# Graph attention walks: when a gather of source rows may overwrite its staging slot

## Chip, cores and metric

One core of a Trainium2 chip runs the whole program. The metric is the time of one execution on the device in microseconds, the median of several runs. PE is TensorE (matmuls), DVE VectorE, ACT ScalarE, POOL GpSimd, SP the engine that only issues DMAs.

## What is computed

Four layers over a graph of 3125 nodes with 256 features and 50000 edges, each a graph attention followed by a feed-forward with experts. The change concerns the graph attentions of layers 0, 1 and 2 (layer 2 has two of them), which all have this form:

```python
h = einsum('nd,dhf->nhf', x, W)                      # 8 heads of 32
logits = leaky_relu(al_s[src] + al_d[dst], 0.2)      # one per edge and head
m = segment_max(logits, dst)
e = exp(logits - m[dst])
z = segment_sum(e, dst)
out = segment_sum(h[src] * e[..., None], dst) / z
```

Edges are sorted by destination, so a run of 128 edges falls into one block of 128 destination nodes.

## The kernel before

Everything runs in one program, phase after phase; within a phase each engine has its own instruction stream, written out by hand, and waits on semaphores. `gat_layer` makes one attention: `project` writes a row of 272 float32 for each node to HBM (`h_rows`: the features of 8 heads, each with a one behind it, and the 8 source logits), then `gat_edges` walks over the edges. It is called four times; in the trace its tiles are called l_edges (layers 0 and 1 together), l2a_edges and l2b_edges.

`gat_edges` has 416 tiles of 128 edges, in NCK = 26 chunks of CK = 16 tiles. The 16 tiles are handled in four groups of GR = 4. For chunk c:

- POOL gathers for each tile u the 128 rows of its source nodes from `h_rows` into `stage[:, c % SL, u, :]`, one indirect DMA each (line 659). The staging tile has SL = 3 slots, a chunk each. Each DMA adds 16 to `gathered[c % SL]` when it has landed. The stream is fully unrolled and in order.
- SP loads `rel_b`, the edges' places in their block, two chunks deep.
- DVE makes a one-hot matrix of the places (`nodes_hot`, L679), PE multiplies it with the destination logits (`expand`), and DVE adds source and destination logits for all 16 tiles at once in `logits` (L684, L687). L687 reads the gathered rows and so waits until all 16 gathers of its chunk have landed. It is the first use of the gathered rows.
- The running maximum of the logits over edges of one destination follows in three steps between DVE, PE and ACT: `tile_ends`, `tile_tops`, `edge_maxima`, and then `exponents`. PE turns the logits for the first of them (`turn_logits`, L866), and DVE's scan L694 waits for that.
- DVE weighs a group of four tiles with the exponents (`weigh`, L750, reads the staged rows, writes `msg`, adds one to `msg_built`). PE multiplies each tile with its one-hot matrix (`scatter`, L893) into one of four PSUM tiles. DVE adds each of the 16 products to the sums in SBUF (`adds`, L769, adds one to `added`).

The chunks overlap: DVE's body for chunk c holds the weighing and adding of chunk c and, in between, the steps that prepare chunk c + 1:

```python
def chunk(c, j, i, after):
    weigh(c, i, 0)
    blks = block_ids(nc, mybir.EngineType.DVE, K, c)
    rescale(c, blks[0])
    if after >= 1:
        logits(c + 1, j, i + 1)
    for g, step in enumerate((tile_ends, tile_tops, edge_maxima)):
        weigh(c, i, g + 1)
        ...
            step(c + 1, i + 1, adds(c, g, blks))
```

`step` makes its own instructions with the four adds of group g between them; the adds of the last group come at the end of the body. DVE's loop holds six chunks to a turn, four turns, and two chunks follow it. `added` starts at GR, so after tile u of chunk c has been added it stands at GR + c * CK + u + 1.

Of the kernel before, what the change touches and what calls it, by code (L numbers as in the profile page):

```python
# [44 lines left out]
CK = 16  # L45
NCK = STEPS // CK
GR = 4
# [556 lines left out]
def gat_edges(nc, K, name, h_rows, adp, acc, loops):  # L604
# [3 lines left out]
    NG4 = CK // GR  # L608
    SUM0 = 16
    SL, PER = 3, 6  # L610
    assert (NCK - 2) % PER == 0 and PER % SL == 0 and PER % 2 == 0
    with Phase(nc, name) as ph:
        stage = ph.sb("stage", [P, SL, CK, RW])
# [30 lines left out]
        gathered = [ph.sem(f"gathered{m}") for m in range(SL)]  # L644
# [6 lines left out]
        with nc.Block() as block:  # L651
            @block.gpsimd
            def _(pool):
                for c in range(NCK):
                    for g in range(NG4):
                        if c >= SL:
                            pool.wait_ge(msg_built, NG4 * (c - SL) + g + 1)
                        for u in range(g * GR, (g + 1) * GR):
                            nc.gpsimd.indirect_dma_start(out=stage[:, c % SL, u, :], out_offset=None, in_=h_rows,  # L659
                                                         in_offset=bass.IndirectOffsetOnAxis(ap=K.src_t[:, c * CK + u:c * CK + u + 1], axis=0)).then_inc(gathered[c % SL], 16)  # L660

            @block.sync
            def _(sp):
# [2215 lines left out]
```

## Time and profile before

| | |
|---|---|
| median of 3 runs | 7057.41 us (7054.59 to 7061.34) |
| the profiled execution | 7058.04 us, its span in the profile 7056.3 us |
| mean granted clock of TensorE | 0.80 |
| busy over the span | PE 72%, DVE 57%, POOL 41%, ACT 34% |
| gathers of the four walks (line 659) | 1664, 949 ns on POOL each (median) |

The span is the time from the first to the last instruction. A busy time is that in which the engine executed something; waiting for a semaphore is not counted. The granted clock is TensorE's mean clock as a share of 2.4 GHz; its two levels are 1.2 and 2.4 GHz.

### The profile page before, as it was taken

The page shows a single profiled execution, that of the slowest core. Times are in us where ns is not written, and L with a number is a line of the kernel's source. Part 1 is how long each engine was busy: PE and PEld are TensorE (multiplying, and loading weights), DVE is VectorE, ACT ScalarE, POOL GpSimd, SP SyncE. Part 2 cuts the span into 40 slices and gives each one's busy share as a digit, 9 for nine tenths or more (in the row PEclk, how much of TensorE's full clock was granted, in tenths as well). Part 3 has the DMA queues.
Part 4 walks back from the last instruction along what each step waited for, and adds up shares of the span by engine and source line. Part 5 has one row for each costly group of instructions (what it writes and reads, how often), then busy time and mean ns, then how long its engine had stood idle before and what let it go on. Part 6 is the DMA issues. An engine that isn't in the chain of part 4 may idle for free. (4 is left out here: it accounts for less than half of the span.)

```text
span 7056.3 us, 81787 instructions
## 1 busy us (share of the span) xinstructions
PE 5055.8 (72%) x19601; PEld 3558.9 (50%) x19602; DVE 4032.7 (57%) x8435; ACT 2395.4 (34%) x5749; POOL 2886.3 (41%) x2894
## 2 busy tenths in 40 slices
PE   0677658637776856764767488888979998476998
PEld 0444435424444634443444344446767887354776
DVE  5566732356665256775777677762147776794112
ACT  0333312113332123332333255542215554362333
POOL 1666332327660046643765277760006776000000
PEclk9666659866666966676777699998999999796999
DMA  3443223224440034433443111110019998461000
GB/s 90 134 119 114 62 72 104 86 80 128 115 113 14 2 104 126 116 84 110 129 121 91 41 30 32 31 19 18 7 47 337 359 360 265 122 194 13 11 12 23
DMA packets 455526, 711.53 MB, mean 101 GB/s; under 512 B 105113, under 2 KB 334038, under 8 KB 455014
## 3 DMA queue, kind: packets, MB, share of 16 engines
q0 software_dynamic: 142432, 380.88, 19.7%
q1 hardware_dynamic: 310442, 318.36, 14.2%
q10 hardware_dynamic: 2304, 8.52, 0.3%
q8 instruction: 112, 1.84, 0.1%
q14 instruction: 236, 1.93, 0.1%
HBM read 604.94 MB, written 102.97 MB: 100 GB/s over the span
## 5 line engine op out<-in xcount | busy, mean ns | idle before, releaser
L659 POOL DMA_INDIRECT l_edges_stage<-l_h_rows,src_t x832 | 805.9, 969 | 448.0 <-issue 242.9
L893 PE MATMUL l_edges_ps_sum<-l_edges_msg,l_edges_hot 128*128 128x264 f32 x1664 | 736.0, 605 | 316.8 <-DVE l_attn_acc L769 162.1
L2112 POOL DMA_INDIRECT l_edge_kv<-l_kv_rows,src_t x416 | 467.4, 1123 | 737.2 <-POOLq L2025 558.6
L893 PEld LDWEIGHTS l_edges_ps_sum<-l_edges_msg,l_edges_hot 128*128 128x128 f32 x1664 | 444.4, 289 | 521.9 <-DVE l_attn_acc L769 281.6
L2548 POOL DMA_INDIRECT l_gate_edges_srow<-l_gate_src_rows,l_gate_edges_idx x512 | 567.7, 1109 | 248.9 <-issue 155.8
L2682 PE MATMUL l_gate_edges_ps<-l_gate_edges_wide,l_gate_edges_hot_lo 128*128 128x500 f32 x1024 | 491.4, 637 | 122.5 <-DVE l_gate_edges_wide L2610 122.5
L659 POOL DMA_INDIRECT l2a_edges_stage<-l2a_h_rows,src_t x416 | 400.3, 962 | 221.3 <-issue 121.8
L659 POOL DMA_INDIRECT l2b_edges_stage<-l2b_h_rows,src_t x416 | 402.9, 968 | 206.3 <-issue 121.5
L893 PE MATMUL l2a_edges_ps_sum<-l2a_edges_msg,l2a_edges_hot 128*128 128x272 f32 x832 | 345.5, 564 | 173.7 <-DVE l2a_edges_msg L750 87.4
L893 PE MATMUL l2b_edges_ps_sum<-l2b_edges_msg,l2b_edges_hot 128*128 128x272 f32 x832 | 338.9, 554 | 169.4 <-DVE l2b_edges_msg L750 83.7
L769 DVE TENSOR_TENSOR l_attn_acc<-l_attn_acc,l_edges_ps_sum 128x264 f32 x832 | 350.9, 422 | 82.2 <-DVE l_attn_acc L769 36.1
L2682 PEld LDWEIGHTS l_gate_edges_ps<-l_gate_edges_wide,l_gate_edges_hot_lo 128*128 128x128 f32 x1024 | 206.5, 207 | 367.4 <-issue 211.5
L2213 PE MATMUL l_edge_ps_e<-l_edge_w,l_edge_eaT 128*128 128x256 f32 x1664 | 377.4, 380 | 0.0
L2333 DVE SCALAR_TENSOR_TENSOR l3f_acc<-l_experts_psb,l3f_g,l3f_acc 128x256 f32<-128x256 f32 x200 | 96.8, 484 | 443.3 <-PE l_experts_psb L2364 443.3
L2213 PEld LDWEIGHTS l_edge_ps_e<-l_edge_w,l_edge_eaT 128*128 128x128 f32 x1664 | 317.7, 191 | 43.8
L893 PEld LDWEIGHTS l2a_edges_ps_sum<-l2a_edges_msg,l2a_edges_hot 128*128 128x128 f32 x832 | 193.4, 259 | 285.4 <-DVE l2a_attn_acc L769 158.4
L893 PEld LDWEIGHTS l2b_edges_ps_sum<-l2b_edges_msg,l2b_edges_hot 128*128 128x128 f32 x832 | 188.1, 254 | 281.6 <-DVE l2b_attn_acc L769 160.9
L2394 ACT ACTIVATE l_experts_hT<-l_experts_psa,l_experts_sc_pair 128x320 f32<-128x320 f32 x320 | 197.5, 617 | 342.0 <-PE l_experts_psa L2355 321.9
L2610 DVE TENSOR_TENSOR l_gate_edges_wide<-l_gate_edges_hot_hi,l_gate_edges_val 128x500 f32<-128x500 f32 x512 | 307.6, 674 | 6.6 <-issue 0.4
L2639 ACT ACTIVATE l_gate_edges_hot_lo<-col,l_gate_edges_nlo 128x128 f32<-128x128 f32 x512 | 156.5, 388 | 336.3 <-PE l_gate_edges_ps L2682 336.3
L750 DVE TENSOR_TENSOR l_edges_msg<-l_edges_stage,l_edges_ps_p 128x1056 f32<-128x1056 f32 x208 | 259.5, 1247 | 19.3 <-issue 18.4
L1136 PE MATMUL l_agg_ps<-l_agg_msg,l_agg_hot 128*128 128x264 f32 x832 | 210.3, 411 | 83.6 <-DVE l_attn_acc L1101 70.0
(764 smaller groups left out, 10618.1 us busy)
## 6 DMA issues: line engine op xcount, KB each, us to landing
l_val_rows<-l_edge_vj SPq DMA_DIRECT2D x104, 512.0 KB, 5.5
l_agg_stage<-l_val_rows SPq DMA_DIRECT2D x52, 1024.0 KB, 5.5
l_edge_ea<-in_edge_attr SPq DMA_DIRECT2D x388, 128.0 KB, 5.2
l_edges_rel_b<-rel_rows SPq DMA_DIRECT2D x52, 512.0 KB, 3.9
l_experts_w<-in_L_ffn_w SPq DMA_DIRECT2D x32, 512.0 KB, 4.7
l_gate_edges_lo_b<-l_gate_edges_lo_rows SPq DMA_DIRECT2D x64, 256.0 KB, 3.2
l_edges_stage<-l_h_rows,src_t POOLq DMA_INDIRECT x832, 2.8
l2a_edges_rel_b<-rel_rows SPq DMA_DIRECT2D x26, 512.0 KB, 4.1
```

The costliest lines, as they stand in the source:

```text
L659: nc.gpsimd.indirect_dma_start(out=stage[:, c % SL, u, :], out_offset=None, in_=h_rows, in_offset=bass.IndirectOffsetOnAxis(ap=K.src_t[:, ...
L750: nc.vector.tensor_tensor(msg[:, g % 2, :, 0:HW].rearrange("p u (h c) -> p u h c", c=HC), stage[:, i % SL, g * GR:(g + 1) * GR, 0:HW].rear ...
L769: nc.vector.tensor_tensor(to, to, ps_sum[u][:], ALU.add).then_inc(added, 1)
L893: nc.tensor.matmul(ps_sum[u][:], hot[:, g, u, :], msg[:, g % 2, u, :], start=True, stop=True).then_inc(summed, 1)
L1136: nc.tensor.matmul(ps[u][:], hot[:, n % 2, u, :], msg[:, n % 2, u, :], start=True, stop=True).then_inc(summed, 1)
L2112: nc.gpsimd.indirect_dma_start(out=kv[:, m, u, :], out_offset=None, in_=kv_rows, in_offset=bass.IndirectOffsetOnAxis(ap=K.src_t[:, n * EB ...
L2213: last = nc.tensor.matmul(ps_e[h][:, u, :], eaT[:, n % ES, 2 * h + u, c, :], w[:, c, :], start=(c == 0), stop=(c == DC - 1))
L2394: nc.scalar.activation(hT[l][:, v % 2, f, half * HALF:(half + 1) * HALF], psa[n % NA][:], ACT.Relu, bias=sc_pair[:, 1, l, v // NG, f:f + 1 ...
L2548: nc.gpsimd.indirect_dma_start(out=srow[:, n % 4, u, :], out_offset=None, in_=src_rows, in_offset=bass.IndirectOffsetOnAxis(ap=idx[:, n * ...
L2610: nc.vector.tensor_tensor(wide[:, s, u], bcast(hot_hi[:, n % 3, u, :], GV), val[:, s, u, :].unsqueeze(1).to_broadcast([P, NT, GV]), ALU.mu ...
L2639: nc.scalar.activation(hot_lo[:, s, u, :], K.col[:], ACT.Abs, bias=nlo[:, n * GB + u:n * GB + u + 1]).then_inc(near_lo, 1)
L2682: nc.tensor.matmul(flat, hot_lo[:, n % 2, u, :], wide[:, n % 2, u].rearrange("p t f -> p (t f)"), start=False, stop=False).then_inc(summed, 1)
```

## The change

Before, the four gathers of group g of chunk c waited until the group g of chunk c - 3, which was in the same slot, had been weighed (`msg_built`). Now each gather has a wait of its own: tile u of chunk c waits until tile u of chunk c - 2 has been added to the sums (`added`). The wait begins with chunk 2 where it began with chunk 3. The slots, the gathers, their order and all other engines' code stay as they were.

```diff
                 for c in range(NCK):
-                    for g in range(NG4):
-                        if c >= SL:
-                            pool.wait_ge(msg_built, NG4 * (c - SL) + g + 1)
-                        for u in range(g * GR, (g + 1) * GR):
-                            nc.gpsimd.indirect_dma_start(out=stage[:, c % SL, u, :], out_offset=None, in_=h_rows,
-                                                         in_offset=bass.IndirectOffsetOnAxis(ap=K.src_t[:, c * CK + u:c * CK + u + 1], axis=0)).then_inc(gathered[c % SL], 16)
+                    for u in range(CK):
+                        if c >= 2:
+                            pool.wait_ge(added, GR + (c - 2) * CK + u + 1)
+                        nc.gpsimd.indirect_dma_start(out=stage[:, c % SL, u, :], out_offset=None, in_=h_rows,
+                                                     in_offset=bass.IndirectOffsetOnAxis(ap=K.src_t[:, c * CK + u:c * CK + u + 1], axis=0)).then_inc(gathered[c % SL], 16)
```

## Rows read from the trace of the kernel before

**Rows 1.** Windows, one per walk: length, busy us per engine, PEclk, DMA share, GB/s.

```profile
249.98:829.21 579.23, 427.37 (x1386) 280.00 (x1387) 396.92 (x936) 195.43 (x525) 371.35 (x383) 0.65 0.41 113
1570.57:2142.91 572.34, 420.65 (x1386) 275.03 (x1387) 397.02 (x936) 195.43 (x525) 370.94 (x383) 0.66 0.42 114
2585.26:3152.26 567.00, 398.40 (x1386) 248.13 (x1387) 401.35 (x960) 212.16 (x618) 367.52 (x383) 0.69 0.42 115
3311.40:3868.54 557.14, 391.93 (x1386) 242.04 (x1387) 401.29 (x960) 212.15 (x618) 371.03 (x383) 0.71 0.43 117
```

**Rows 2.** Line 659's instructions: ns min/median/max, who waited for it, landing times.

```profile
L659 POOL DMA_INDIRECT l_edges_stage<-l_h_rows,src_t x832: 943/949/1404, 208.1 to 2113.7; - x167
...
  DVE l_edges_z L687: 41.9, 4
...
DMA to landing us min/median/max: 2.7/2.8/8.2
```

**Rows 3.** Timeline of DVE at the first walk's start: start, us, operation, [idle <-releaser].

```profile
249.98 0.29 DVE L687 TENSOR_TENSOR l_edges_z<-l_edges_stage,l_edges_ad 128x128 f32<-128x128 f32 x1 [9.67 <-DMA l_edges_stage<-l_h_rows,src_t]
...
251.68 0.41 DVE L694 TENSOR_TENSOR_SCAN l_edges_local<-cuts_f,l_edges_ps_w 128x128 f32<-128x128 f32 x1
252.01 0.40 DVE L769 TENSOR_TENSOR l_attn_acc<-l_attn_acc,l_edges_ps_sum 128x264 f32 x1
```

**Rows 4.** Timeline of DVE, a plain chunk of the first walk.

```profile
584.08 1.25 DVE L750 TENSOR_TENSOR l_edges_msg<-l_edges_stage,l_edges_ps_p 128x1056 f32<-128x1056 f32 x1
...
586.28 0.29 DVE L687 TENSOR_TENSOR l_edges_z<-l_edges_stage,l_edges_ad 128x128 f32<-128x128 f32 x1
...
589.82 0.42 DVE L694 TENSOR_TENSOR_SCAN l_edges_local<-cuts_f,l_edges_ps_w 128x128 f32<-128x128 f32 x1 [1.76 <-PE l_edges_ps_w L866]
590.16 0.40 DVE L769 TENSOR_TENSOR l_attn_acc<-l_attn_acc,l_edges_ps_sum 128x264 f32 x1
...
605.72 0.43 DVE L769 TENSOR_TENSOR l_attn_acc<-l_attn_acc,l_edges_ps_sum 128x264 f32 x1
...
610.18 0.29 DVE L687 TENSOR_TENSOR l_edges_z<-l_edges_stage,l_edges_ad 128x128 f32<-128x128 f32 x1
```

**Rows 5.** Timeline of PE in that chunk.

```profile
585.57 3.88 PE L893 MATMUL l_edges_ps_sum<-l_edges_msg,l_edges_hot 128*128 128x264 f32 x8 [2.75 <-DVE l_edges_msg L750]
589.25 0.42 PE L866 MATMUL l_edges_ps_w<-ident,l_edges_lg 128*128 128x128 f32 x1
```

**Rows 6.** Timeline of POOL: a chunk's first and last gather, the next's first.

```profile
561.64 0.94 POOL L659 DMA_INDIRECT l_edges_stage<-l_h_rows,src_t  x1 [3.67 <-DVE l_edges_msg L750]
...
580.88 0.95 POOL L659 DMA_INDIRECT l_edges_stage<-l_h_rows,src_t  x1 [0.30 <-issue]
585.60 0.95 POOL L659 DMA_INDIRECT l_edges_stage<-l_h_rows,src_t  x1 [3.77 <-DVE l_edges_msg L750]
```

**Rows 7.** Timeline of POOL there: the second chunk's last gather.

```profile
247.13 0.95 POOL L659 DMA_INDIRECT l_edges_stage<-l_h_rows,src_t  x1 [0.30 <-issue]
```

**Rows 8.** Windows of three plain chunks at different granted clocks, columns as above.

```profile
586.28:610.18 23.90, 17.98 (x60) 11.62 (x59) 16.47 (x39) 8.38 (x24) 15.60 (x17) 0.64 0.40 115
2771.23:2796.35 25.12, 18.37 (x60) 12.15 (x59) 16.81 (x41) 9.17 (x27) 15.40 (x17) 0.57 0.39 110
3636.19:3657.63 21.44, 14.99 (x60) 8.82 (x59) 16.62 (x41) 9.07 (x27) 15.79 (x17) 0.90 0.43 129
```

**Rows 9.** Timeline of DVE where its loop of six chunks jumps back.

```profile
662.20 0.40 DVE L769 TENSOR_TENSOR l_attn_acc<-l_attn_acc,l_edges_ps_sum 128x264 f32 x1
...
682.87 1.25 DVE L750 TENSOR_TENSOR l_edges_msg<-l_edges_stage,l_edges_ps_p 128x1056 f32<-128x1056 f32 x1 [2.65 <-issue]
...
685.27 0.29 DVE L687 TENSOR_TENSOR l_edges_z<-l_edges_stage,l_edges_ad 128x128 f32<-128x128 f32 x1
...
689.00 0.40 DVE L769 TENSOR_TENSOR l_attn_acc<-l_attn_acc,l_edges_ps_sum 128x264 f32 x1
```

**Rows 10.** Timeline of DVE, the first add after the first walk's last logits.

```profile
832.71 0.41 DVE L769 TENSOR_TENSOR l_attn_acc<-l_attn_acc,l_edges_ps_sum 128x264 f32 x1
```

## The prediction

> **What bounds the walks now.** The change touches only the four walks over the edges (two GAT layers, then l2a and l2b). I first read the windows of each walk [rows 1], from the second chunk's logits to the last chunk's: 579.23, 572.34, 567.00 and 557.14 us, together 2275.71 us for 96 intervals, a mean of 23.7 us per chunk. POOL is busy 371 of 579 us there and DVE 397; neither is full. Next the view of the gather line [rows 2]: one gather holds POOL 949 ns, the median landing is 2.8 us after its start, and in the two walks of the first layers DVE waited for gathered rows only 4 times. Those four are the first two chunks of each walk, before any lead is built up; one of them is in [rows 3]. Everywhere else the gathers are early.
>
> The timeline of a plain chunk shows what sets the 23.9 us [rows 4, 5]. DVE adds the logits (L687, at 586.28), weighs the next group (L750) and then stands idle 1.76 us for PE, which has to finish the four scatters of the group before (585.57 + 3.88 us) before it reaches the turn of the logits (589.25). The first tile is then added at 590.16 + 0.40 = 590.56, the thirteenth at 605.72 + 0.43 = 606.15, and the next logits start at 610.18. So a chunk is 4.28 us from logits to first add, and 19.62 us from there to the next logits: a chain between DVE and PE.
>
> POOL in the same stretch [rows 6]: 16 gathers from 561.64 to 580.88, 19.24 us from first start to last, then a wait of 3.77 us until the weighing that ends at 584.08 + 1.25 = 585.33 [rows 4] frees the slot; the gather starts at 585.60, 0.27 us behind it. The gather that started at 580.88 is the last one of the chunk whose logits run at 610.18: a lead of 29.3 us, of which 2.8 us is needed.
>
> **What the change does to that lead.** The 16 waits in place of 4 cost nothing where they are met already: each group's first gather now stands behind a wait, and within the 16 gathers of [rows 6] it keeps the pitch of 19.24 / 15 = 1.28 us (0.95 busy, 0.30 between). If each wait had a price of its own it would lengthen the pitch; I take zero and leave an upward margin. No DMA, byte or arithmetic is added or taken away, and SP's loads of rel_rows keep their own wait.
>
> The release is what moves. Tile u of chunk c may be gathered 0.27 us after tile u of chunk c-2 has been added. Its rows are wanted by the logits of chunk c, which DVE issues early in chunk c-1, ahead of chunk c-1's own adds. Queued behind the first wait on POOL are the other 15 gathers, and behind those the next chunk's; DVE's L687 waits for all 16, and behind it in DVE's order stand the next weighing, all the scans and the adds that release the next gathers. That closes a loop, from one L687 to the next:
>
> logits to first add + release + 15 pitches + landing of the last.
>
> The first term with the wait in place is in the trace already, at the start of each walk. There L687 stood 9.67 us for gathered rows and began at 249.98; PE had long finished its scatters, the scan at 251.68 had no idle ahead of it, and the first add ended at 252.01 + 0.40 = 252.41 [rows 3]. That is 2.43 us in place of 4.28, so 1.85 us of the stall is paid out of the wait for PE. The landing comes from the same place: the last gather of that chunk started at 247.13 [rows 7], 2.85 us before L687.
>
> Loop: 2.43 + 0.27 + 19.24 + 2.85 = 24.8 us. The DVE and PE chain alone would give 2.43 + 19.62 = 22.05, so L687 waits some 2.7 us in a plain chunk, and the loop is the bound. That wait is over the 1.85 us needed to hide PE, which is consistent with taking 2.43.
>
> The other 15 waits: by pitch the thirteenth gather would start 0.27 + 12 x 1.28 = 15.63 us after the first add; the thirteenth add ends 15.59 us after it [rows 4], and with 0.27 the gather can start at 15.86. So this wait binds by 0.2 us at that chunk's granted clock of 0.64 [rows 8], and not in faster chunks. I take 24.85 us for a plain interval.
>
> Two kinds of interval differ. DVE's loop holds six chunks, and three times in a walk its jump back leaves 2.65 us idle ahead of a weighing [rows 9]; from the first add's end (662.60) to the next logits (685.27) is 22.67 us. With 2.43 ahead of it, 25.1: DVE's own chain, just over the gathers' loop. The logits there don't wait, so PE is not hidden, and the next first add comes 4.13 us later (685.27 to 689.40): 4.13 + 0.27 + 19.24 + 2.85 = 26.5 us.
>
> **Sum.** Per walk 18 x 24.85 + 3 x 25.1 + 3 x 26.5 = 602.1 us; four walks 2408; minus 2275.7 [rows 1]: +132 us. After the last logits the first add comes 2.43 us later instead of 3.91 (829.21 to 833.12) [rows 1, 10]: -1.5 us four times, -6. Together **+126 us**. The profiled execution took 7058.0 us (span 7056.3 and 1.7 around it), the median is 7057.4: 7184 or 7183. I say 7183.
>
> The landing is the term where the Trainium skill has a figure. The row says 2.85 us [rows 3, 7]. The page "DMA: Bandwidth & Descriptors", section "Anatomy of one DMA — SWDGE (gpsimd) path", puts a DMA issued from GpSimd at some 2.0 us and the bytes over 436 GB/s; for 128 rows of 272 float32 that is an estimate of 2.3 us. By it the loop is 0.5 us shorter in the 84 intervals that hang on it, and the sum some 44 us smaller. The trace's duration is used.
>
> **Bounds of the likeliest case.** Low: the least gather of [rows 2], 943 ns, with 0.30 between, gives 18.7 us of pitch, and the least landing 2.7: 24.1 us, 0.75 less in 84 intervals, -63: +63 us, 7120. High: TensorE's granted clock falls. A chunk at a mean of 0.57 (of its levels 1.2 and 2.4 GHz, 0.5 and 1) took 25.12 us [rows 8] and not 23.90 [rows 4]; were all of that 1.2 us put ahead of the thirteenth add in the 72 plain intervals, +96: +222 us, 7279. PE's idle changes little in the loop (it waits for the logits where it ran late before), so I expect neither end.
>
> **Rivals.**
> 1. PE's wait is not absorbed. If the first add still comes 4.28 us behind the logits, plain and after-jump intervals are 26.6 us and the jump's 26.95: 4 x (21 x 26.6 + 3 x 26.95) - 2275.7 = +282, 7339. Against it stands the start of all walks, where a late L687 was followed by a scan with no idle [rows 3]. For it: PE at a low clock could still be scattering.
> 2. The waits are hidden: two chunks are nearly 48 us, and a lead of 29 us is far more than 2.8 [rows 6]. 7058, no change. Against it: the lead must cover 16 gathers one behind the other, not one; from first add to next logits DVE needs 19.62 us, the gathers 0.27 + 19.24 + 2.85 = 22.4. It decides only if that falls below 19.6. The Trainium skill's main page, section "Best Practices", says to double-buffer so that DMA overlaps with compute; read as "two chunks are enough", this is that case, and the rows above speak against it.
> 3. Faster: the even pace lifts TensorE's clock. A chunk at a granted 0.90 took 21.44 us [rows 8]. With 21 such intervals and three with the 3 us of the jump a walk takes 524 us, 4 x 524 - 2276 = -180, 6878. It decides only from the point where the gathers' loop is under 23.7 us; with the least pitch and landing in [rows 2] it is still 24.1. Hardly any chance.
>
> **How the numbers follow.** The loop with PE absorbed 0.80, PE not absorbed 0.11, hidden 0.06, faster 0.03. The prediction is the first one's 7183. The range, 7125 to 7290, holds nearly all of its bounds and reaches some way towards the first rival. About 0.2% (14 us) is what a measurement of this kernel can tell from no change: faster 0.03, same 0.06, slower 0.91.
>
> **What would show it.** In the profile after: L687 waits for gathered rows in some 20 of 26 chunks of each walk, 2 to 5 us each, and not four times in two walks; the gathers' idle before them moves from L750 to L769, once per chunk and not 16 times; the wait of L694 for PE nearly vanishes; plain intervals from L687 to L687 are 24.6 to 25.1 us in all four walks, at whatever clock; the four walks' windows are near 602 us each, so the fastest walk of before loses most. I am wrong if intervals are near 26.6 (first rival), if the gather's pitch or landing grows with the waits, or if L687 doesn't wait.

## The result and the profile after

The changed kernel takes 7241.13 us (median of 8 runs, 7234.58 to 7252.65) where the kernel before takes 7059.38 in the runs beside it: a ratio of 1.0258, 95% interval 1.0246 to 1.0269. The profiled execution has a span of 7231.5 us, 175.2 more than before. All lines behind the edit stand one lower: L686 is the former L687, L768 the former L769, L658 the gather.

The windows from the second chunk's logits to the last chunk's, one for each walk, answer to [rows 1] (length, busy us per engine, granted clock, DMA share, GB/s):

```profile
248.66:859.53 610.87, 419.56 (x1392) 265.72 (x1392) 398.41 (x937) 196.96 (x528) 367.50 (x384) 0.66 0.39 107
1600.07:2211.76 611.69, 424.21 (x1392) 269.60 (x1392) 397.47 (x936) 196.94 (x528) 368.43 (x384) 0.66 0.39 107
2652.11:3268.55 616.44, 423.94 (x1392) 260.06 (x1392) 402.15 (x961) 214.28 (x624) 367.76 (x384) 0.67 0.39 106
3429.55:4042.80 613.25, 424.39 (x1392) 264.55 (x1392) 402.44 (x960) 214.26 (x624) 368.52 (x384) 0.68 0.39 106
```

Together 2452.25 us, 176.5 more than the 2275.71 of before. The walks that took 557 to 579 us now take 611 to 616: no longer a matter of how fast PE and DVE are in each, but one and the same length. DVE and POOL are busy as long as before.

The view of the gather's line says who waits for it, and for whom it waits (us in total, times; answers to [rows 2]):

```profile
  DVE l_attn_acc L768: 332.2, 294
...
who waited for it (us, times):
  DVE l_edges_z L686: 197.1, 48
  DVE l2b_edges_z L686: 95.9, 25
  DVE l2a_edges_z L686: 95.1, 23
...
DMA to landing us min/median/max: 2.7/2.8/8.2
```

DVE's L686 waited 96 times in 104 chunks for gathered rows, eight of them at the walks' starts as before. The waits of DVE in the first walk, of the kernel after (us in total, times, longest):

```profile
DVE l_edges_z L686 <- DMA l_edges_stage<-l_h_rows,src_t: 77.3, 21, 9.3
...
DVE l_edges_local L693 <- PE l_edges_ps_w L865: 4.6, 3, 1.6
```

and of the kernel before:

```profile
DVE l_edges_local L694 <- PE l_edges_ps_w L866: 39.7, 23, 1.8
...
DVE l_edges_z L687 <- DMA l_edges_stage<-l_h_rows,src_t: 9.7, 1, 9.7
```

The 9.7 us are the wait at the walk's start, which lies ahead of what the view of after covers. So within the walk a wait of 77.3 us is new. The scan's wait for PE falls from 39.7 to 4.6 us, which pays 35.1 of it, somewhat under half. DVE's other waits for PE in the two views are 10.5 us shorter together (83.3 where they were 93.8). What is left, 31.7 us, is what the walk's window grew by (610.87 - 579.23 = 31.64).

One plain interval shows the loop closed. DVE's timeline of it (answers to [rows 3, 4]):

```profile
602.34 0.29 DVE L686 TENSOR_TENSOR l_edges_z<-l_edges_stage,l_edges_ad 128x128 f32<-128x128 f32 x1 [3.12 <-DMA l_edges_stage<-l_h_rows,src_t]
...
604.04 0.41 DVE L693 TENSOR_TENSOR_SCAN l_edges_local<-cuts_f,l_edges_ps_w 128x128 f32<-128x128 f32 x1
604.37 0.40 DVE L768 TENSOR_TENSOR l_attn_acc<-l_attn_acc,l_edges_ps_sum 128x264 f32 x1
...
609.76 0.43 DVE L768 TENSOR_TENSOR l_attn_acc<-l_attn_acc,l_edges_ps_sum 128x264 f32 x1
...
627.43 0.29 DVE L686 TENSOR_TENSOR l_edges_z<-l_edges_stage,l_edges_ad 128x128 f32<-128x128 f32 x1 [2.91 <-DMA l_edges_stage<-l_h_rows,src_t]
```

and POOL's, with the first, fifth, ninth, thirteenth and last gather (answers to [rows 6, 7]):

```profile
605.04 0.94 POOL L658 DMA_INDIRECT l_edges_stage<-l_h_rows,src_t  x1 [4.64 <-DVE l_attn_acc L768]
...
610.46 0.94 POOL L658 DMA_INDIRECT l_edges_stage<-l_h_rows,src_t  x1 [0.73 <-DVE l_attn_acc L768]
...
615.61 0.94 POOL L658 DMA_INDIRECT l_edges_stage<-l_h_rows,src_t  x1 [0.46 <-DVE l_attn_acc L768]
...
620.78 0.94 POOL L658 DMA_INDIRECT l_edges_stage<-l_h_rows,src_t  x1 [0.40 <-DVE l_attn_acc L768]
...
624.53 0.95 POOL L658 DMA_INDIRECT l_edges_stage<-l_h_rows,src_t  x1 [0.30 <-issue]
```

From 602.34 the first add ends 2.43 us later (604.77), the first gather starts 0.27 behind it (605.04), the last 19.49 behind that (624.53), and L686 follows 2.90 us after (627.43): 25.09 us, with nothing left over. What is to be seen besides is that three of the other gathers waited too, each at the head of a further group of adds, beyond the 0.30 us that lie between any two gathers.

The last interval of each walk is another matter. DVE and POOL at the end of the first walk:

```profile
828.96 0.29 DVE L686 TENSOR_TENSOR l_edges_z<-l_edges_stage,l_edges_ad 128x128 f32<-128x128 f32 x1 [2.91 <-DMA l_edges_stage<-l_h_rows,src_t]
...
859.53 0.29 DVE L686 TENSOR_TENSOR l_edges_z<-l_edges_stage,l_edges_ad 128x128 f32<-128x128 f32 x1 [9.29 <-DMA l_edges_stage<-l_h_rows,src_t]
```

```profile
851.55 0.95 POOL L658 DMA_INDIRECT l_edges_stage<-l_h_rows,src_t  x1 [0.30 <-issue]
```

Here L686 comes 7.98 us after the last gather's start and not 2.9, and the interval from 828.96 is 30.57 us long.

### The profile page after: what moved, and what is told of

It is laid out like the page before. It is cut to its first block and busy times, and to the rows that moved or that the text cites. A ratio compares the mean times of both kernels' runs of the same rounds, so it can differ in the third digit from the quotient of the medians.

```text
span 7231.5 us, 81787 instructions
## 1 busy us (share of the span) xinstructions
PE 5105.7 (71%) x19601; PEld 3575.2 (49%) x19602; DVE 4036.6 (56%) x8435; ACT 2394.6 (33%) x5749; POOL 2866.8 (40%) x2894
## 5 line engine op out<-in xcount | busy, mean ns | idle before, releaser
L658 POOL DMA_INDIRECT l_edges_stage<-l_h_rows,src_t x832 | 796.8, 958 | 571.4 <-DVE l_attn_acc L768 332.2
L892 PEld LDWEIGHTS l_edges_ps_sum<-l_edges_msg,l_edges_hot 128*128 128x128 f32 x1664 | 428.4, 282 | 540.5 <-DVE l_attn_acc L768 297.4
L658 POOL DMA_INDIRECT l2a_edges_stage<-l2a_h_rows,src_t x416 | 398.3, 957 | 290.7 <-DVE l2a_attn_acc L768 175.5
L658 POOL DMA_INDIRECT l2b_edges_stage<-l2b_h_rows,src_t x416 | 399.0, 959 | 286.9 <-DVE l2b_attn_acc L768 170.6
L892 PE MATMUL l2a_edges_ps_sum<-l2a_edges_msg,l2a_edges_hot 128*128 128x272 f32 x832 | 364.9, 594 | 178.6 <-DVE l2a_attn_acc L768 90.8
L892 PE MATMUL l2b_edges_ps_sum<-l2b_edges_msg,l2b_edges_hot 128*128 128x272 f32 x832 | 365.1, 596 | 176.7 <-DVE l2b_attn_acc L768 90.8
L768 DVE TENSOR_TENSOR l_attn_acc<-l_attn_acc,l_edges_ps_sum 128x264 f32 x832 | 350.7, 422 | 80.6 <-DVE l_attn_acc L768 36.5
L892 PEld LDWEIGHTS l2b_edges_ps_sum<-l2b_edges_msg,l2b_edges_hot 128*128 128x128 f32 x832 | 211.7, 279 | 281.3 <-DVE l2b_attn_acc L768 151.6
L892 PEld LDWEIGHTS l2a_edges_ps_sum<-l2a_edges_msg,l2a_edges_hot 128*128 128x128 f32 x832 | 208.4, 276 | 285.6 <-DVE l2a_attn_acc L768 155.4
```

The lines of the kernel that those rows point to most:

```text
L768: nc.vector.tensor_tensor(to, to, ps_sum[u][:], ALU.add).then_inc(added, 1)
L892: nc.tensor.matmul(ps_sum[u][:], hot[:, g, u, :], msg[:, g % 2, u, :], start=True, stop=True).then_inc(summed, 1)
```

## The experiments

Two theories stood against each other. The loop: the time comes from the point of release, since the logits of a chunk wait for 16 gathers in a row that may only begin behind an add of DVE, which itself follows the logits before. The rival: the 16 waits in place of four have a price, some 0.15 us each. A third question was what made the last landings late.

**three_back.** All 16 waits on the adds, one chunk earlier.

```diff
-                        if c >= 2:
-                            pool.wait_ge(added, GR + (c - 2) * CK + u + 1)
+                        if c >= 3:
+                            pool.wait_ge(added, GR + (c - 3) * CK + u + 1)
```

> The 16 waits on the adds are kept, one chunk earlier: tile u of chunk c waits until tile u of chunk c-3 has been added. Loop theory (the time comes from the point of release, two chunks back): the gathers have a chunk more of lead, L686 no longer waits, and the time is that of the kernel before, 7060 us (7050 to 7075). Rival (each wait has a price: 182 us over 12 more waits in 100 chunks, 0.15 us each, or a wait on the adds is dearer than one on the weighing): as after, 7240 us.

Measured: 7059.93 us (10 runs), ratio to before 1.0001 (0.9990 to 1.0013). Who waited for the gathers, in its profile:

```profile
  DVE l_edges_z L686: 41.6, 4
  DVE l2a_edges_z L686: 21.2, 2
  DVE l2b_edges_z L686: 21.0, 2
```

These are the eight waits at the walks' starts and no others, as before. So neither the number of the waits nor the semaphore costs anything that the measurement can tell (0.13%): the whole loss is the chunk.

**two_slots.** The kernel before with a staging tile of two slots: four waits, on the weighing of chunk c-2.

```diff
-    SL, PER = 3, 6
+    SL, PER = 2, 6
```

> The kernel before with two staging slots: four waits a chunk, on the weighing, but two chunks back. Loop theory: the weighing of a group of chunk c-2 comes ahead of the adds, the first one even ahead of the logits of chunk c-1, so the gathers start some 3.4 us earlier than after's (1 us ahead of L687 and not 2.7 us behind it); 0.27 + 19.2 + 2.9 - 1.0 = 21.4 us is below a plain interval of 23.9 and L687 waits little: 7060 to 7090 us, of which up to 15 are the late landings at the walk's end. Rival (two chunks are too few, whatever they are counted from): as after, 7240 us.

Measured: 7066.97 us (10 runs), ratio 1.0010 (1.0000 to 1.0020). Two chunks back is not too near in itself. In a plain chunk the first weighing comes ahead of the logits and not behind them: a chunk's first gather starts 4.92 us ahead of the first add's end where in after it starts 0.27 behind it (means of the plain intervals), and these 5.2 us decide. Who waited for the gathers in its profile: 16 waits, eight of them at the starts, four at the ends (the row below is the first walk's), four in between.

```profile
825.50 0.29 DVE L687 TENSOR_TENSOR l_edges_z<-l_edges_stage,l_edges_ad 128x128 f32<-128x128 f32 x1 [3.02 <-DMA l_edges_stage<-l_h_rows,src_t]
```

**first_only.** As after, but only a chunk's first gather waits.

```diff
-                        if c >= 2:
-                            pool.wait_ge(added, GR + (c - 2) * CK + u + 1)
+                        if c >= 2 and u == 0:
+                            pool.wait_ge(added, GR + (c - 2) * CK + 1)
```

> As after, but only the first gather of a chunk waits; the 15 others follow at POOL's own pace. Loop theory: the first wait closes the loop, the others only cost what the 5th, 9th and 13th gather stand idle, 0.59 us in a plain interval (68 of them), so 2.43 + 0.27 + 18.9 + 2.9 = 24.5 us and a gain of some 45 us on after: 7195 us (7180 to 7215). Rival (price of the waits): 15 of 16 waits are gone and so is most of the loss, 7070 us.

Measured: 7213.83 us (4 runs), ratio 1.0227 (1.0209 to 1.0244). One wait in 16 keeps nearly the whole loss, so it is that one which closes the loop. The gain on after is some 27 us and not 45. There are 68 plain intervals, 17 in a walk: the 24 without the three of the jumps, the three behind them and the last. Over these the stretch from first to last gather falls from 19.52 to 19.12 us on the mean, 0.4 x 68 = 27. The idle time did vanish (0.59 us of it), but the gathers themselves ran longer: what the first 15 of an interval take beyond 0.949 us each rises from 0.13 to 0.32 us. Of these 0.19 us, 0.12 fall on gathers that run beside DVE's one-hot operation (L678): their mean goes from 1.04 to 1.17 us, the longest takes 1.42. The other 0.07 falls on gathers that don't. No run takes the cause apart.

**late_five.** The first four gathers wait for the fifth add.

```diff
-                            pool.wait_ge(added, GR + (c - 2) * CK + u + 1)
+                            pool.wait_ge(added, GR + (c - 2) * CK + max(u, 4) + 1)
```

> As after, but the first four gathers of a chunk wait for the fifth add of chunk c-2 and not for the first to fourth. Loop theory: every us by which the first gather is released later lengthens every interval by 1 us. In after the fifth add ends 7.48 us behind the logits (836.44 - 828.96) where the first ends at 2.43; so 7.48 + 0.27 + 19.1 + 2.9 = 29.7 us in all 96 intervals (the jumps of DVE's loop hidden) and 5 more at each walk's end: 4 x 24 x 29.7 + 20 = 2871 us where after has 2452: 7660 us (7630 to 7720). Rival (the loss is a price of the waits, or anything else that does not hang on the point of release): 7240 us.

Measured: 7695.96 us (2 runs), ratio 1.0898 (1.0872 to 1.0924). DVE in a plain interval of the first walk, and POOL's first and last gather in it:

```profile
520.82 0.29 DVE L686 TENSOR_TENSOR l_edges_z<-l_edges_stage,l_edges_ad 128x128 f32<-128x128 f32 x1 [7.65 <-DMA l_edges_stage<-l_h_rows,src_t]
...
527.88 0.43 DVE L768 TENSOR_TENSOR l_attn_acc<-l_attn_acc,l_edges_ps_sum 128x264 f32 x1
...
550.50 0.29 DVE L686 TENSOR_TENSOR l_edges_z<-l_edges_stage,l_edges_ad 128x128 f32<-128x128 f32 x1 [7.97 <-DMA l_edges_stage<-l_h_rows,src_t]
```

```profile
528.58 0.94 POOL L658 DMA_INDIRECT l_edges_stage<-l_h_rows,src_t  x1 [9.72 <-DVE l_attn_acc L768]
...
547.58 0.95 POOL L658 DMA_INDIRECT l_edges_stage<-l_h_rows,src_t  x1 [0.30 <-issue]
```

7.49 to the fifth add's end, 0.27, 19.00, 2.92: 29.68 us. The loop takes the later release in full. The sum was 36 us short because the fifth add comes 7.85 us behind the logits on the mean of 96 intervals, not 7.48 (0.37 x 96 = 36).

**pad_rows.** The list of edges is filled up behind the 50000th with edges of weight zero; their source was node 0. In the sorted list they make up the end of the last chunk. Here their sources are spread over nodes 0 to 1675.

```diff
-                nc.gpsimd.memset(spare[:, 0, :], 0)
+                nc.gpsimd.iota(spare[:, 0, :], [[0, 2], [1, (EPAD - N_EDGES) // 4]], base=0, channel_multiplier=0)
```

> As after, but the padding edges at the end of the list have source rows 0 to 1675 and not all row 0 (their weight is zero either way). Hot row theory (the last 12 gathers of a walk, which are all padding, land late because 128 descriptors of each read one row): they land after 2.9 us like all others, the last interval of each walk falls from 30.7 to 25.5 us, 7220 us (7215 to 7227). Rival (the end of the queue is slow, whatever it reads): 7241 us and landings of 8 us as before.

Measured: 7218.58 us (4 runs), ratio 1.0232 (1.0215 to 1.0250). The last gathers of the second walk alone, first in after, then in pad_rows:

```profile
L658 POOL DMA_INDIRECT l_edges_stage<-l_h_rows,src_t x15: 942/946/1307, 2185.9 to 2203.9; - x15
...
DMA to landing us min/median/max: 2.7/5.6/7.8
```

```profile
L658 POOL DMA_INDIRECT l_edges_stage<-l_h_rows,src_t x15: 942/947/1154, 2177.7 to 2195.4; - x15
...
DMA to landing us min/median/max: 2.7/2.8/3.0
```

Same place in the stream, same number of bytes, other rows: the late landings at a walk's end come from the padding, whose descriptors all read one row. The last interval falls from 30.68 to 25.19 us (mean of four walks).

**two_slots_pad** and **before_pad.** The same edit of the padding in two_slots and in the kernel before.

> Two staging slots, four waits on the weighing, and padding edges spread over rows 0 to 1675. Loop theory with hot row: in two_slots the walks' last interval was 26.7 to 27.5 us because the padding landed late; with landings of 2.9 it is a plain one, some 12 us less than two_slots: 7055 us, the same as the kernel before (7045 to 7065). Rival (the 7 us of two_slots are the shorter lead itself): 7067 us.

> The kernel before with padding edges spread over rows 0 to 1675. Its last gathers land late too, but 29 us ahead of their use, so nothing waits for them in the four walks: 7060 us, no change. Rival (late landings cost something else, in the fourth layer's walk with its own gathers by the same list, for one): some us faster.

Measured: 7058.68 us, ratio 0.9993 (0.9983 to 1.0003), and 7057.53 us, ratio 0.9993 (0.9980 to 1.0006), 12 runs each. Neither differs from before by more than the measurement tells. The times of two_slots and two_slots_pad hardly part the two theories; the traces do: the walks' last interval is 26.99 us in two_slots and 23.57 in two_slots_pad (means of four walks). With the padding spread, two slots do what three did. In the kernel before, a lead of 29 us hides the late landings altogether. None of these versions beats the kernel before; two_slots_pad equals it with a third less staging.

## Why the prediction came out as it did

The direction, the mechanism and the range were right: 7183 forecast, 7241 measured, +126 us forecast against +175.2 in the profiled span. By its steps:

1. **The loop as the bound.** Right. three_back takes the loss away by moving the release alone, late_five makes it larger by what the release is later, first_only shows which wait it is.
2. **First add 2.43 us behind the logits, 1.85 us of PE's wait absorbed.** Right: 2.43 or 2.44 in all 68 plain intervals. With it the first rival falls, which had 4.28 and 7339 us.
3. **Release 0.27, landing 2.85.** Right where rows are spread: 0.27 and 2.90 (means of the 68). The estimate of 2.3 us from the Trainium skill's page "DMA: Bandwidth & Descriptors", section "Anatomy of one DMA — SWDGE (gpsimd) path", is not what this gather takes; by it the forecast would have been 44 us lower and further off.
4. **The other 15 waits.** Mis-sized. The prediction put only the thirteenth gather to the test, expected one wait in a chunk and took 24.85 us for a plain interval; it is 25.13 (24.43 to 25.89). The fifth, ninth and thirteenth gather wait at the head of a group of adds in 51, 37 and 30 of the 68, 0.59 us in all on the mean. Its own chunk [rows 4] would have told at the fifth add:

```profile
595.49 0.43 DVE L769 TENSOR_TENSOR l_attn_acc<-l_attn_acc,l_edges_ps_sum 128x264 f32 x1
```

It ends at 595.92, 5.36 us behind the first, so the fifth gather may start at 5.36 + 0.27 = 5.63 us, and by the pitch of 1.28 it is there at 0.27 + 4 x 1.28 = 5.39. And that pitch held two longer gathers late in the chunk (1.04 and 1.30 us); the others come at 1.25 and so wait a little longer. 0.28 x 68 = +19 us.
5. **The landing at the walk's end.** This is the largest miss: the last interval is 30.68 us, 5.83 over the 24.85 that the sum has for it, four times: +23 us. The prediction took the landing of one gather at a walk's start for all of them. The maximum of 8.2 us stood in [rows 2]; in the kernel before it lies in the last chunk of the first walk, where the lead hid it:

```profile
L659 POOL DMA_INDIRECT l_edges_stage<-l_h_rows,src_t x16: 943/949/1097, 780.3 to 799.4; - x16
...
DMA to landing us min/median/max: 2.7/5.7/8.2
```

6. **The jumps of DVE's loop.** 25.73 where 25.1 was forecast and 26.0 where 26.5 was, 12 intervals each: +8 and -6. After some jumps L686 still waited, and PE was then partly hidden.
7. **After the last logits.** The first add does come 2.43 us later, but only part of the 1.5 us lasts: from the last logits to the last add the four walks together take 138.5 us where they took 136.6, +2 and not -6. The first two walks are 2.0 us shorter there together; the last two are 2.0 and 1.9 us longer. For the last walk these are the windows of before and of after:

```profile
3868.54:3902.32 33.78, 23.08 (x74) 13.10 (x72) 25.71 (x57) 11.08 (x33) 0.00 (x0) 0.91 0.00 0
```

```profile
4042.80:4078.48 35.68, 24.17 (x66) 14.25 (x66) 25.71 (x57) 8.95 (x27) 0.00 (x0) 0.69 0.00 0
```

The granted clock of the stretch, a mean of its levels 0.5 and 1, is 0.69 where it was 0.91 (0.70 and 0.92 in the third walk). In both walks PE takes 3.4 to 4.0 us there for each of the second to fourth group of scatters of the last chunk but one, where it took 2.6 to 2.9. What the first add gained is lost along with that; no run holds the clock to show it alone.

The sum: 126 + 19 + 23 + 8 - 6 + 8 = 178 in the walks; all else in the program is 3 us shorter in this execution.

The second rival (hidden) would need the gathers' 22.4 us to go into 19.6. It falls with the 96 waits; but two_slots shows where it is right: the rule on double-buffering in the Trainium skill, page "Trainium Kernel Development and Optimization", section "Best Practices", holds for two slots that are released by the weighing (ratio 1.0010), and the trace of after shows no overlap to spare when the same two chunks are counted from the add. The third (clock): the granted clock is 0.66 to 0.68 in the windows of after, 0.65 to 0.71 in [rows 1]; no gain from there, and none could have come under a loop that hardly touches PE.

## What to carry to other kernels

A lead counted in chunks says little; follow it as a loop, from the release of a buffer through all transfers that queue behind it in order to the consumer, and from there back to whatever makes the next release. Here the consumer of a chunk stands, on the same engine, ahead of the add that releases the next chunk's transfers. So the whole transfer time of a chunk comes into the period, though there is a third slot; with the same adds counted three chunks back (three_back) it doesn't. And where a change takes lead away, look up where the slowest transfers of before are: a maximum that a long lead hid comes to light.

## What the runs showed of the hardware

A gather of 128 rows in which every descriptor reads the same row of HBM lands later than one with spread rows, and the delay adds up: in the last chunk of a walk of after, with gathers issued some 1.25 us apart, landing times climb by some 0.4 us from one to the next, from 2.8 us at the second gather to about 8 at the sixteenth. With the padding spread (pad_rows) the gathers of that chunk land after 2.7 to 3.0 us. And a wait on POOL that is already met costs nothing that shows: the gap between gathers is 0.30 us in before, where 12 of 16 have none, and in three_back, where all have one from the fourth chunk on.
